# Value products placed between the loads of turned weights in the attention loop

## The chip, the cores and the metric

The kernel runs on one core of a Trainium2 chip. The metric is the device time of one execution in microseconds (us). Most executions of this kernel agree within 0.3%.

## The reference, cut to what matters

The program is a chain of four graph layers over 1250 nodes with 512 features and 40000 edges. The change touches the last of them, a graph transformer with two attention blocks:

```python
for l in range(2):
    q = ((x @ Wq[l].T + bq[l]) * scaling).reshape(n, 8, 64)
    k = (x @ Wk[l].T).reshape(n, 8, 64)
    v = (x @ Wv[l].T).reshape(n, 8, 64)
    scores = einsum('ehd,ehd->eh', q[tgt], k[srcidx])
    m = segment_max(scores, tgt, num_segments=n)
    p = exp(scores - m[tgt])
    s = segment_sum(p, tgt, num_segments=n)
    w = p / (s[tgt] + 1e-16)
    agg = segment_sum(w[:, :, None] * v[srcidx], tgt, num_segments=n)
    x = batchnorm(x + agg.reshape(n, 512) @ Wo[l].T + bo[l])
    ...   # feed forward and a second batch norm
```

The kernel computes it densely. A matrix prepared earlier, with an entry for each pair of target and source that says how near they are (how many edges join them, or that there are none), is added to the scores of all pairs, so that a pair without an edge gets weight zero. The division by `s` is done after the loop, on the sums.

## The kernel before, in words

The nodes are padded to 1280 = 10 tiles of 128 (`TILES`). In each of the two blocks, the function `attention` goes over the 10 tiles of targets and, in each tile, over 4 **pairs** of heads (`j`). That makes 40 pairs in a block and 80 in the program; the loop over tiles (`over_tiles`) is a hardware loop of two tiles an iteration, with the first and the last tiles written out. Everything is in fp32. For one pair:

- **score** (TensorE, L1936): 6 products of 64 rows, head by head, put 2 x 1280 scores of 128 targets in five PSUM banks (`ps_s`).
- **mask** (VectorE, L2024): one instruction a head adds the nearness, writes `s` (128 x 1280) and keeps the extreme of each row in `low`.
- **raise** (ScalarE, L1987): one exponential a head, in place in `s`, with a read of the row sum behind it.
- **turn** (TensorE, L1951): 20 transposes of 128 x 128 in 5 **loads** of 4. A load fills one PSUM bank (`ps_t`, two banks taken in turn) and holds two chunks of sources for both heads. This text calls them T0 to T4.
- **copy** (ScalarE, L1998): one instruction a load brings it from `ps_t` to `pt` in SBUF. Load l may be turned only when the copy of load l - 2 has freed its bank: the wait on `turned_out` in `turn`.
- **mix** (TensorE, L1965): the value products. For each of 10 chunks of sources, two products (one a head) with 64 columns of `vr` as weights and 128 columns of `pt` as moving data, added up in `ps_o`. The two heads write different halves of the partitions. The two chunks of load l are called M0 to M4 here. M(l) waits for the copy of load l.
- **write** (VectorE, L2030): copies `ps_o` to `qt`.

The order on each engine is that of the text. TensorE does, in a step, the scores of the next pair and then the turns and the value products of this pair: S, T0 T1 T2 T3 T4, M0 M1 M2 M3 M4. ScalarE does the five copies of this pair and then the two exponentials of the next. VectorE masks the next pair and then writes this one. An fp32 product is recorded as two MATMULs (20 value products are 40 records), a transpose as one.

Of the kernel before, what the change touches and what calls it, by code (L numbers as in the profile page):

```python
# [21 lines left out]
P = 128  # L22
NODES, EDGES, D = 1250, 40000, 512

TILES = -(-NODES // P)
# [110 lines left out]
def over_tiles(engine, step, ahead, behind):  # L136
    in_turn(engine, step, ahead, behind, 2, TILES, 1)
# [1704 lines left out]
def attention(k, signals, layer, qt, kt, vr, sums, loaded, loads):  # L1842
# [3 lines left out]
    nc = k.nc  # L1846
    with ExitStack() as ctx:
# [3 lines left out]
        def sb(name, shape, dt=F32):  # L1851
            return ctx.enter_context(nc.sbuf_tensor(f"{name}_{names}", shape, dt))

        pairs_a_tile, loads_a_pair = HEADS // 2, 2 * TILES // 4
        near_by = [sb(f"near_by{b}", [P, COLS]) for b in range(2)]
        q = [sb(f"q{b}", [P, pairs_a_tile, P]) for b in range(2)]
        s = [[sb(f"s{b}{hh}", [P, COLS]) for hh in range(2)] for b in range(2)]
# [5 lines left out]
        shared_bank, scored, masked, raised = signals.shared_bank, signals.scored, signals.masked, signals.raised  # L1863
        turned, turned_out = signals.turned, signals.turned_out
        mixed, written = signals.mixed, signals.written
# [3 lines left out]
        ps_t = [k.psum[:, 5 + b] for b in range(2)]  # L1869
# [4 lines left out]
        def pairs(step):  # L1874

            def tile(near):
                for j in range(pairs_a_tile):
                    step(lambda d: (near((j + d) // pairs_a_tile), (j + d) % pairs_a_tile))
            return tile

        with nc.Block() as block:
            @block.sync
            def _(sp):
                def fetch(near):
                    n = near(1)
                    if n.exists():
                        if n.reaches(2):

                            sp.wait_ge(masked, (tiles0 + n.g - 1) * HEADS)
                        sp.dma_start(near_by[n.two][:], k.by_target_d[:, bass.ds(n.g * COLS, COLS)]  # L1890
                                     ).then_inc(near_in[n.two], 16)
                    if near(0).fixed and near(0).g == 1:

                        for out, in_ in loads:
                            sp.dma_start(out, in_).then_inc(loaded, 16)

                over_tiles(sp, fetch, 1, 0)
# [21 lines left out]
            @block.tensor  # L1919
            def _(pe):  # L1920
                def score(n, j):
                    e = (tiles0 + n.g) * pairs_a_tile + j
                    if j == 0:
                        pe.wait_ge(q_in, tiles0 + n.g + 1)
                    if n.reaches(1) or j >= 1:

                        pe.wait_ge(masked, 2 * e)
                    for at in range(3):

                        for hh in range(2):  # L1930
                            if at == 2 and hh == 0:

                                pe.wait_ge(shared_bank, e + 1)
                            c0, cw = chunks[hh][at]
                            rows = slice(DH * hh, DH * hh + DH)
                            last = nc.tensor.matmul(ps_s[:, hh * COLS + c0:hh * COLS + c0 + cw], q[n.two][rows, j],  # L1936
                                                    kt[rows, j, c0:c0 + cw], start=True, stop=True)
                            if at == 0 and hh == 1:
                                last.then_inc(shared_bank, 1)
                    last.then_inc(scored, 1)  # L1940

                def turn(n, j):
                    e = (tiles0 + n.g) * pairs_a_tile + j
                    pe.wait_ge(raised, 2 * e + 2)
                    for l in range(loads_a_pair):
                        if n.reaches(1) or j * loads_a_pair + l >= 2:

                            pe.wait_ge(turned_out, e * loads_a_pair + l - 1)
                        for i in range(4):
                            c0 = (2 * l + i // 2) * P  # L1950
                            last = nc.tensor.transpose(ps_t[(j + l) % 2][:, i * P:(i + 1) * P],  # L1951
                                                       s[j % 2][i % 2][:, c0:c0 + P], k.ident[:])
                        last.then_inc(turned, 1)

                def mix(n, j):
                    e = (tiles0 + n.g) * pairs_a_tile + j
                    if n.reaches(1) or j >= 1:

                        pe.wait_ge(written, e)
                    for c in range(TILES):  # L1960
                        if c % 2 == 0:
                            pe.wait_ge(turned_out, e * loads_a_pair + c // 2 + 1)
                        for hh in range(2):
                            h0 = (2 * j + hh) * DH
                            last = nc.tensor.matmul(ps_o[hh * DH:hh * DH + DH], vr[:, c, h0:h0 + DH], pt[:, c, hh],  # L1965
                                                    start=c == 0, stop=c == TILES - 1)
                    last.then_inc(mixed, 1)

                def step(pair):
                    if pair(1)[0].exists():  # L1970
                        score(*pair(1))
                    if pair(0)[0].exists():
                        turn(*pair(0))
                        mix(*pair(0))

                over_tiles(pe, pairs(step), 1, 0)

            @block.scalar
# [254 lines left out]
```

## Time and profile before

| | us |
|---|---|
| median of three runs | 4505.43 (4504.4 to 4509.54) |
| the profiled execution | 4505.65 |
| its span, first to last instruction | 4503.9 |
| attention loop, first block | about 3476 to 3808 of the span |
| attention loop, second block | about 4020 to 4352 of the span |
| one pair of heads in the hardware loop | 7.95 |
| TensorE busy | 3717.0 (83%) |

The two loops together take some 660 us, 15% of the span. The rest of the program (sorting, the graph layers before, the dense products) isn't touched. A timeline row gives the start, the time from the start of its first to the end of its last instruction, the engine, the line, the data and how many instructions are merged in it. MATMULs overlap one another, so their pace is read from start to start and not from their durations.

### The profile page before, as it was taken

How to read it: one execution, taken by the hardware profiler on the slowest of the kernel's cores; microseconds unless marked ns; L12 is line 12 of the kernel's file. 1: busy time of each engine (PE TensorE's matmuls, PEld its weight loads, DVE VectorE, ACT ScalarE, POOL GpSimd, SP SyncE). 2: the span in 40 equal slices, each digit the busy share in tenths (PEclk: the TensorE clock that was granted, in tenths of full speed). 3: DMA queues.
4: the chain of work that ended last, by engine and by line, in shares of the span. 5: the costliest groups of instructions: out<-in, count | busy, mean ns of one | idle time of the engine just before them, and what ended most of it. 6: DMA issues, size and time to landing. Idle time of an engine off the chain costs nothing. (4 is left out here: it accounts for less than half of the span.)

```text
span 4503.9 us, 69272 instructions
## 1 busy us (share of the span) xinstructions
PE 3717.0 (83%) x18818; PEld 2182.8 (48%) x18819; DVE 2655.2 (59%) x5781; ACT 1880.6 (42%) x3959; POOL 2020.2 (45%) x2320
## 2 busy tenths in 40 slices
PE   6899936659964899987888888884889998799984
PEld 4566612225523677763333333333444776447762
DVE  6344427860034699987999999994331434314345
ACT  1011117750001466655666666661111665126641
POOL 1888889960000566647888888880000000000000
PEclk9999969999986799998999999997999999899997
DMA  4333333220000677875444444442200100000000
GB/s 114 80 78 79 79 113 98 75 103 0 0 3 28 193 232 231 231 178 168 141 139 140 138 135 141 139 123 103 86 0 12 47 23 7 19 12 25 19 6 23
DMA packets 374759, 400.87 MB, mean 89 GB/s; under 512 B 180421, under 2 KB 275969, under 8 KB 374374
## 3 DMA queue, kind: packets, MB, share of 16 engines
q1 hardware_dynamic: 280690, 197.48, 15.3%
q0 software_dynamic: 76288, 183.66, 14.6%
q10 hardware_dynamic: 17652, 18.05, 1.2%
q8 instruction: 77, 1.26, 0.1%
q14 instruction: 52, 0.43, 0.0%
HBM read 328.32 MB, written 70.38 MB: 89 GB/s over the span
## 5 line engine op out<-in xcount | busy, mean ns | idle before, releaser
L294 PE MATMUL psum<-other_hot,attr_parts 125*96 125x512 bf16 (+1 forms) x2880 | 525.7, 346 | 58.6 <-DVE other_hot L358 58.6
L274 POOL DMA_INDIRECT records<-stage,index x320 | 432.3, 1351 | 195.2 <-issue 195.2
L1516 PE MATMUL psum<-mix,stack 128*128 128x512 bf16 x1408 | 367.9, 384 | 146.3 <-DVE weights L1609 122.9
L1575 ACT ACTIVATE second<-vz,rec_m 128x128 f32<-128x128 f32 x1056 | 347.0, 391 | 331.9 <-POOL vz L1491 331.9
L294 PEld LDWEIGHTS psum<-other_hot,attr_parts 125*96 125x96 bf16 x2880 | 342.3, 124 | 241.0 <-DVE attr_parts L352 36.9
L1469 POOL DMA_INDIRECT xsrc<-xs_d,rec_m x352 | 398.8, 1133 | 125.6 <-issue 52.6
L1167 POOL DMA_INDIRECT source<-p_d,rec_h x352 | 336.8, 957 | 174.8 <-issue 90.4
L533 PE MATMUL psum<-other_wide,key_hot 128*128 128x512 bf16 (+1 forms) x1056 | 210.8, 351 | 183.6 <-POOL key_hot L493 181.2
L1528 PE MATMUL psum<-message,mhot 128*128 128x512 f32 x704 | 360.0, 593 | 1.6 <-DVE message L1621 1.6
L2024 DVE CUSTOM_DVE_ANT_0 s<-psum,near_by 128x1280 f32<-128x1280 f32 x160 | 232.2, 1489 | 186.7 <-PE psum L1936 177.5
L1516 PEld LDWEIGHTS psum<-mix,stack 128*128 128x128 bf16 x1408 | 109.8, 98 | 433.2 <-DVE weights L1609 318.5
L1479 POOL TENSOR_SCALAR mhot<-lane,rec_m 128x128 f32<-128x128 f16 x352 | 308.2, 876 | 13.4
L1998 ACT ACTIVATE pt<-psum 128x512 f32<-128x512 f32 x400 | 221.7, 595 | 203.7 <-PE psum L1951 203.7
L1913 POOL COPY q<-qt 128x512 f32 (+1 forms) x20 | 12.1, 609 | 654.4 <-POOLq L605 650.9
L1531 PE MATMUL psum<-second,mhot 128*128 128x384 f32 x704 | 284.7, 486 | 1.3 <-ACT second L1575 1.3
L1904 POOL COPY sums<-summed 128x8 f32 (+1 forms) x20 | 3.8, 190 | 625.5 <-ACT s L1987 625.5
L493 POOL TENSOR_SCALAR key_hot<-lane,record 128x128 bf16<-128x128 f16 x352 | 274.3, 797 | 0.0
L1951 PE MATMUL psum<-ident,s 128*128 128x128 f32 x1600 | 232.1, 284 | 39.8 <-ACT pt L1998 37.7
L533 PEld LDWEIGHTS psum<-other_wide,key_hot 128*128 128x128 bf16 x1056 | 97.8, 99 | 296.5 <-issue 120.9
L1609 DVE TENSOR_TENSOR weights<-left,psum 128x512 f32<-128x512 f32 x352 | 238.2, 677 | 0.0
L1194 PE MATMUL psum<-p_parts,hot_t 128*128 x1056 | 218.0, 330 | 7.1 <-DVE prod L1337 5.4
L1951 PEld LDWEIGHTS psum<-ident,s 128*128 128x128 f32 x1600 | 169.7, 141 | 110.7 <-ACT pt L1998 75.5
(295 smaller groups left out, 7485.7 us busy)
## 6 DMA issues: line engine op xcount, KB each, us to landing
record<-records SPq DMA_DIRECT2D x88, 272.0 KB, 2.7
rec_h<-records SPq DMA_DIRECT2D x88, 272.0 KB, 3.8
rec_m<-records SPq DMA_DIRECT2D x88, 272.0 KB, 3.0
stack_d<-parts SPq DMA_DIRECT2D x352, 64.0 KB
stack<-stack_d SPq DMA_DIRECT2D x352, 64.0 KB
stage<-in_edge_attr SPq DMA_DIRECT2D x20, 750.0 KB
near_by<-by_target_d SPq DMA_DIRECT2D x20, 640.0 KB, 3.9
w<-in_L_gnn_W SPq DMA_DIRECT2D x4, 2048.0 KB
```

Of the source, the lines that this page charges most:

```text
L274: nc.gpsimd.indirect_dma_start(k.records[:, :], bass.IndirectOffsetOnAxis(ap=index[b][:, f:f + 1], axis=0), stage[b][:, f, :], None).then_ ...
L294: mm = nc.tensor.matmul(ps_sums[:, c0:c0 + cw], parts[n.two][:, j, f], hot[f][:, c0:c0 + cw], start=n.fixed and n.g == 0 and f == 0 and j ...
L493: last = nc.gpsimd.tensor_scalar(key_hot[n.two][:, t], k.lane[:], record[n.slot][:, t, C_KEY:C_KEY + 1], None, ALU.is_equal)
L533: last = nc.tensor.matmul(ps[n.two][:, c, 0:cw], key_hot[n.two][:, t], other_hot[t][:, c0:c0 + cw], start=t == 0, stop=t == SUB - 1)
L1167: nc.gpsimd.indirect_dma_start(source[n.slot][:, t, :], None, k.p1_d[:, :], bass.IndirectOffsetOnAxis(ap=record[n.slot][:, t, C_OTHER:C_OT ...
L1469: nc.gpsimd.indirect_dma_start(source[n.slot][:, t, :], None, k.xs_d[:, :], bass.IndirectOffsetOnAxis(ap=record[n.slot][:, t, C_OTHER:C_OT ...
L1479: nc.gpsimd.tensor_scalar(hot[n.two][:, t], k.lane[:], record[n.slot][:, t, C_KEY:C_KEY + 1], None, ALU.is_equal).then_inc(hot_ready, 1)
L1516: last = nc.tensor.matmul(ps[t % 2].rearrange("p q u -> p (q u)"), stack[n.slot][:, t // 2, kind, (t % 2) * P:(t % 2 + 1) * P], k.mix[:, k ...
L1528: nc.tensor.matmul(ps_sum[n.two], hot[n.two][:, t], message[t][:].rearrange("p q u -> p (q u)"), start=t == 0, stop=False)
L1531: nc.tensor.matmul(ps_sum[n.two][:, P:D], hot[n.two][:, t], second[t][:].rearrange("p q u -> p (q u)"), start=False, stop=t == SUB - 1).th ...
L1575: last = nc.scalar.activation(second[t][:, m], vz[t % 2][:], ACT.Copy, scale=record[n.slot][:, t, SH + 1 + m:SH + 2 + m])
L1951: last = nc.tensor.transpose(ps_t[(j + l) % 2][:, i * P:(i + 1) * P], s[j % 2][i % 2][:, c0:c0 + P], k.ident[:])
```

## The change

Only the program of TensorE in `attention` changes. `turn` and `mix` are split so that each does one load l. A step now issues T0, T1, T2, M0, T3, M1, T4, M2, M3, M4: the value products of a load stand two loads behind its turns. Each load's wait on `turned_out` stays at that load, for the turns and for the value products. The wait on `raised` stands at load 0 of the turns, the wait on `written` at load 0 of the value products, and `mixed` is signalled behind load 4. No instruction is added or removed, and the programs of the other engines are the same apart from line numbers.

```diff
-                def turn(n, j):
+                def turn(n, j, l):
                     e = (tiles0 + n.g) * pairs_a_tile + j
-                    pe.wait_ge(raised, 2 * e + 2)
-                    for l in range(loads_a_pair):
-                        if n.reaches(1) or j * loads_a_pair + l >= 2:
-                            pe.wait_ge(turned_out, e * loads_a_pair + l - 1)
-                        for i in range(4):
...
+                    if l == 0:
+                        pe.wait_ge(raised, 2 * e + 2)
+                    if n.reaches(1) or j * loads_a_pair + l >= 2:
+                        pe.wait_ge(turned_out, e * loads_a_pair + l - 1)
+                    for i in range(4):
...
-                def mix(n, j):
+                def mix(n, j, l):
                     e = (tiles0 + n.g) * pairs_a_tile + j
-                    if n.reaches(1) or j >= 1:
+                    if l == 0 and (n.reaches(1) or j >= 1):
                         pe.wait_ge(written, e)
-                    for c in range(TILES):
-                        if c % 2 == 0:
-                            pe.wait_ge(turned_out, e * loads_a_pair + c // 2 + 1)
+                    pe.wait_ge(turned_out, e * loads_a_pair + l + 1)
+                    for c in (2 * l, 2 * l + 1):
...
-                    last.then_inc(mixed, 1)
+                    if l == loads_a_pair - 1:
+                        last.then_inc(mixed, 1)
...
-                        turn(*pair(0))
-                        mix(*pair(0))
+                        for l in range(loads_a_pair + 2):
+                            if l < loads_a_pair:
+                                turn(*pair(0), l)
+                            if l >= 2:
+                                mix(*pair(0), l - 2)
```

TensorE's order through one pair, before (-) and in the change (+). `psum<-kt,q` are scores, `psum<-ident,s` turns, `psum<-pt,vr` value products; the sizes are those of the result, partitions by columns:

```order
 L1936 MATMUL psum<-kt,q_11 128x256
 L1936 MATMUL psum<-kt,q_11 128x512
-L1951 MATMUL psum<-ident,s_11 128x128 x20
-L1965 MATMUL psum<-pt,vr 64x128 x20
+L1951 MATMUL psum<-ident,s_11 128x128 x12
+L1964 MATMUL psum<-pt,vr 64x128 x4
+L1951 MATMUL psum<-ident,s_11 128x128 x4
+L1964 MATMUL psum<-pt,vr 64x128 x4
+L1951 MATMUL psum<-ident,s_11 128x128 x4
+L1964 MATMUL psum<-pt,vr 64x128 x12
 L1936 MATMUL psum<-kt,q_11 128x512
```

The 20 turns and 20 value products were two runs; now they are six, and the engine goes from turns to value products three times in a pair (once before) and back twice (never before).

TensorE before, from T4 to M1 of one pair, with the waits (`s00_11` and `s01_11` are the scores of the two heads of the pair, `pt_11` the turned weights, `vr0` the values):

```order
L1951 MATMUL psum<-ident,s00_11 128x128 [waits turned_out]
L1951 MATMUL psum<-ident,s01_11 128x128
L1951 MATMUL psum<-ident,s00_11 128x128
L1951 MATMUL psum<-ident,s01_11 128x128
L1965 MATMUL psum<-pt_11,vr0 64x128 [waits turned_out,written]
L1965 MATMUL psum<-pt_11,vr0 64x128 x3
L1965 MATMUL psum<-pt_11,vr0 64x128 [waits turned_out]
L1965 MATMUL psum<-pt_11,vr0 64x128 x3
```

Turns end before value products start. TensorE in the change, from T2 to M1 of the same pair:

```order
L1951 MATMUL psum<-ident,s00_11 128x128 [waits turned_out]
L1951 MATMUL psum<-ident,s01_11 128x128
L1951 MATMUL psum<-ident,s00_11 128x128
L1951 MATMUL psum<-ident,s01_11 128x128
L1964 MATMUL psum<-pt_11,vr0 64x128 [waits turned_out,written]
L1964 MATMUL psum<-pt_11,vr0 64x128 x3
L1951 MATMUL psum<-ident,s00_11 128x128 [waits turned_out]
L1951 MATMUL psum<-ident,s01_11 128x128
L1951 MATMUL psum<-ident,s00_11 128x128
L1951 MATMUL psum<-ident,s01_11 128x128
L1964 MATMUL psum<-pt_11,vr0 64x128 [waits turned_out]
L1964 MATMUL psum<-pt_11,vr0 64x128 x3
```

T3 now has M0 ahead of it; the wait of M0 is for the same copy as that of T2, and the wait of M1 for the same as that of T3.

## Rows read from the trace of the kernel before

**Rows 1.** The page: engines, and the TensorE clock by fortieths of the span.
```profile
PE 3717.0 (83%) x18818; PEld 2182.8 (48%) x18819; DVE 2655.2 (59%) x5781; ACT 1880.6 (42%) x3959; POOL 2020.2 (45%) x2320
...
PEclk9999969999986799998999999997999999899997
```

**Rows 2.** Busy time of each engine by stretch, then clock and DMA: the two loops.
```profile
3476.00:3808.00 332.00, 303.23 (x2880) 229.99 (x2880) 131.67 (x203) 219.43 (x361) 7.65 (x20) 0.99 0.09 30
4020.00:4352.00 332.00, 304.47 (x2884) 229.99 (x2882) 129.76 (x204) 219.70 (x361) 7.88 (x20) 0.99 0.07 21
```

**Rows 3.** Timeline of one pair: start, length, engine, line, data, count, idle before.
```profile
3605.47 2.42 PE L1936 MATMUL psum<-kt,q 64*128 64x512 f32 x12
3605.69 0.29 DVE L2030 COPY qt<-psum 128x128 f32 x1 [2.56 <-PE psum L1965]
...
3607.82 1.09 PE L1951 MATMUL psum<-ident,s 128*128 128x128 f32 x8
3608.19 1.49 DVE L2024 CUSTOM_DVE_ANT_0 s<-psum,near_by 128x1280 f32<-128x1280 f32 x1 [2.20 <-PE psum L1936]
3608.51 1.09 ACT L1998 ACTIVATE pt<-psum 128x512 f32<-128x512 f32 x2 [1.99 <-PE psum L1951]
...
3609.16 1.15 PE L1951 MATMUL psum<-ident,s 128*128 128x128 f32 x8 [0.25 <-ACT pt L1998]
...
3609.85 1.09 ACT L1998 ACTIVATE pt<-psum 128x512 f32<-128x512 f32 x2 [0.26 <-PE psum L1951]
...
3610.50 0.66 PE L1951 MATMUL psum<-ident,s 128*128 128x128 f32 x4 [0.20 <-ACT pt L1998]
...
3611.09 2.40 PE L1965 MATMUL psum<-pt,vr 128*64 128x128 f32 x40
3611.19 0.60 ACT L1998 ACTIVATE pt<-psum 128x512 f32<-128x512 f32 x1 [0.26 <-PE psum L1951]
3611.69 1.35 ACT L1987 ACTIVATE s<-s,low 128x1280 f32<-128x1280 f32 x1
...
3613.42 2.42 PE L1936 MATMUL psum<-kt,q 64*128 64x512 f32 x12
3613.65 0.29 DVE L2030 COPY qt<-psum 128x128 f32 x1 [2.55 <-PE psum L1965]
3614.28 0.19 ACT L1987 ACTIVATION_READ_ACCUMULATOR s<-s,low 128x1 f32 x1
```

**Rows 4.** Groups by line over the whole span: busy, mean ns, idle before and releaser.
```profile
L1951 PE MATMUL psum<-ident,s 128*128 128x128 f32 x1600 | 232.1, 284 | 39.8 <-ACT pt L1998 37.7
...
L1951 PEld LDWEIGHTS psum<-ident,s 128*128 128x128 f32 x1600 | 169.7, 141 | 110.7 <-ACT pt L1998 75.5
```

**Rows 5.** TensorE timeline in narrow windows: single instructions within and between the runs.
```profile
3608.53 0.38 PE L1951 MATMUL psum<-ident,s 128*128 128x128 f32 x2
...
3610.03 0.27 PE L1951 MATMUL psum<-ident,s 128*128 128x128 f32 x1
...
3610.88 0.27 PE L1951 MATMUL psum<-ident,s 128*128 128x128 f32 x1
...
3615.77 0.44 PE L1951 MATMUL psum<-ident,s 128*128 128x128 f32 x2
```

**Rows 6.** TensorE timeline elsewhere: products of 128 rows, then one row, then 128.
```profile
1238.23 1.02 PE L807 MATMUL psum<-w,h 128*128 128x512 f32 x2
...
1238.66 0.59 PE L807 MATMUL psum<-w,h 128*128 128x512 f32 x1
...
1239.18 1.12 PE L807 MATMUL psum<-b,ones_row 1*128 1x512 f32 x2
1240.23 1.12 PE L807 MATMUL psum<-w,h 128*128 128x512 f32 x2
```

More of the change, by code:

```diff
@@ L1940, in score @@
                     last.then_inc(scored, 1)
-                def turn(n, j):
+                def turn(n, j, l):
                     e = (tiles0 + n.g) * pairs_a_tile + j
-                    pe.wait_ge(raised, 2 * e + 2)
-                    for l in range(loads_a_pair):
-                        if n.reaches(1) or j * loads_a_pair + l >= 2:
-                            pe.wait_ge(turned_out, e * loads_a_pair + l - 1)
-                        for i in range(4):
[L1950 to L1953, printed above, removed]
-                def mix(n, j):
+                    if l == 0:
[3 more added lines that the diff above has]
+                    for i in range(4):
+                        c0 = (2 * l + i // 2) * P
+                        last = nc.tensor.transpose(ps_t[(j + l) % 2][:, i * P:(i + 1) * P],
+                                                   s[j % 2][i % 2][:, c0:c0 + P], k.ident[:])
+                    last.then_inc(turned, 1)
+                def mix(n, j, l):
                     e = (tiles0 + n.g) * pairs_a_tile + j
-                    if n.reaches(1) or j >= 1:
+                    if l == 0 and (n.reaches(1) or j >= 1):
                         pe.wait_ge(written, e)
-                    for c in range(TILES):
-                        if c % 2 == 0:
-                            pe.wait_ge(turned_out, e * loads_a_pair + c // 2 + 1)
+                    pe.wait_ge(turned_out, e * loads_a_pair + l + 1)
+                    for c in (2 * l, 2 * l + 1):
                         for hh in range(2):
```

## The prediction

> **What bounds the kernel now.** I read the page first, for where the touched code lies, then the two loops by stretch, then the timeline of one pair, and last single instructions at the seams between two kinds of work. TensorE is busy for 83% of the span [rows 1]. In the loops it is busy for 303 and 304 of 332 us, ScalarE for 219 and VectorE for about 130, at a clock of 0.99, the full 2.4 GHz nearly throughout [rows 2]. The timeline says how the 7.95 us of a pair are made up on TensorE, from start to start [rows 3]: scores 2.35 (3605.47 to 3607.82), T0 and T1 1.34, T2 and T3 1.34, T4 0.59, value products 2.33 (3611.09 to 3613.42). There is no hole but the two waits for ScalarE's copies, 0.25 ahead of T2 and 0.20 ahead of T4. Over the 80 pairs they add up to 37.7 us [rows 4], which is 80 x (0.25 + 0.20) and a little more at the ends. So TensorE's own queue sets the period, and what the change is worth is what it does to that queue.
>
> The marked waits understate it, because a MATMUL still drains while the next one could start. The pace within a run is 0.109 us from start to start: two turns together last 0.38, one lasts 0.27 [rows 5], and the eight of T0 and T1 agree. From the last turn of T3 (3610.03) to the first of T4 (3610.50) it is 0.47 [rows 3, 5], so this wait costs 0.47 - 0.11 = 0.36. A run that starts without weights loaded ahead also makes its second instruction late: at 3615.77 two turns last 0.44, so they start 0.17 apart, 0.055 over the pace [rows 5]. I call this the refill.
>
> **What goes away.** Counted from the start of T0, copy 2 starts at 3609.85 - 3607.82 = 2.03 and ends at 2.63, and it will do so in the change too. With M0 behind T2 and M1 behind T3, T4 comes at about 3.7 (below). The wait ahead of T4 goes: 0.36, and its refill, 0.055. T3 was also just late enough to have a refill of its own: the copies 0 and 1 run from 3608.51 to 3609.60, and T3 waits for the second. A turn starts 0.045 after the copy that it waits for (copy 0 ends at 3608.51 + 0.60 = 3609.11, T2 starts at 3609.16), so T3 starts at 3609.65, right at the pace but with its weights not loaded ahead (the 1.15 of T2 and T3 against 1.09 of T0 and T1 [rows 3]). That is another 0.055. Together 0.47 us a pair. The wait ahead of T2 (0.25 marked) stays, since nothing is put ahead of T2.
>
> **What comes.** The question is whether TensorE can go back and forth between the two kinds of work for nothing. The trace shows the seam T4 to M0 once a pair: the last turn starts at 3610.88 and the first value product at 3611.09 [rows 3, 5], 0.203 before rounding, where the pace is 0.109. Value products to scores: the forty records last 2.40, so the last one starts at 3611.09 + 2.40 - 0.27 = 3613.22, and the scores start at 3613.42, 0.20 again [rows 3]. Both seams change how much of the array is in use: turns use 128 rows by 128 columns, value products 128 by 64 (two products side by side), scores 64 by 128. Far from here, where nothing waits for a semaphore, products of 128 rows start 1238.66 - 1238.23 = 0.43 apart, the step to a product of one row takes 1239.18 - 1238.66 = 0.52, and the step back to 128 rows takes 1240.23 - (1239.18 + 1.12 - 0.59) = 0.52 [rows 6]. So a change of form costs 0.09 in either direction, and it isn't the waits at the seam that cost it. Behind it comes the refill: the forty records have 20 steps and 19 intervals in 2.40 - 0.27 = 2.13, against 19 x 0.109 = 2.07, so 0.05 more. One seam costs 0.094 + 0.051 = 0.145.
>
> The Trainium skill has a rule on this, in "TensorEngine Tiling (Array Packing)", section Tiling Modes, Key Properties: changing the tiling mode, not merely the tile within a mode, drains the TensorE. By that rule each of the four new seams costs as those of the trace do, and the gain of the change is eaten; the trace agrees with it at the three kinds of seam named above (0.20, 0.20, 0.52), and has no seam from value products back to turns.
>
> The change has seven seams a pair where there were three: four more, 4 x 0.145 = 0.58. The two heads' products start 0.007 apart and a step back to turns is counted from the second, which adds 0.014 in all. The sum for a pair: +0.58 + 0.014 - 0.47 = **+0.12 to +0.13 us**. A walk through the pair, from the start of T0, gives the same. T2's last turn starts at 1.73, as before. M0 starts at 1.93 and its last product at 2.315; T3 2.52 to 2.90; M1 3.10 to 3.49; T4 3.69 to 4.07; M2 to M4 4.27 to 5.53; scores at 5.73, where they start at 3613.42 - 3607.82 = 5.60 now. That is +0.13. The scores themselves are unchanged, 2.35, so the period becomes 8.08.
>
> **Does any other engine come to matter?** ScalarE: copy 4 started 0.31 after T4's last turn (3611.19 against 3610.88), so it starts at 4.38 in the pair instead of 3.37, 1.0 later. The exponentials follow as now, so they end at 3614.47 - 3607.82 + 1.0 = 7.66 in the pair [rows 3], and the next T0, which waits for them, is due at 8.08. The slack of 1.3 shrinks to 0.4, but stays. M4 waits for copy 4, which ends at 4.38 + 0.60 = 4.98, and its weights are due at about 5.09: a slack of 0.1 less the signal's 0.045. Copy 3 starts by 3.2 and is needed at 4.7. VectorE: `mask` runs from 0.37 to 3.4 in the pair and `write` once the value products are through, both with time to spare; M0's wait on `written` was met at 3605.98, before T0 began. GpSimd and the DMAs don't see the change. The first and the last tiles are written out and run the same order, so all 80 pairs count.
>
> 80 x 0.129 = 10.3 us. On the profiled execution, 4505.65 with a span of 4503.9, that gives 4515.9; on the median of 4505.43, which I take, **4515.7 us**, +0.23%. About 0.2%, 9.0 us, is what a measurement of this kernel can tell from no change, so the forecast lies just over that line.
>
> **Rivals.**
> 1. *The step from value products back to turns costs less than the others.* This is the one seam of the change that no row shows. The nearest row, from value products to scores, also leaves the 64-column form and costs 0.20, which speaks against it. If the two steps back cost only the refill, they save 2 x 0.094 = 0.19, the pair comes to -0.06, and the kernel to 4505.4 - 4.7 = 4500.7. If they cost nothing at all, 2 x 0.145 = 0.29 is saved and the pair comes to -0.16: 4492.5, -0.29%. The sign turns where a step back costs less than 0.145 - 0.065 = 0.08.
 Over the four new seams that is 0.28 more and the pair at +0.41, 4538; over the two steps back alone it is 0.14 more and the pair at +0.27, 4527. I give it weight because an effect that the rows lack is as likely to be dear as cheap.
> 3. *The seams cost nothing and the 0.09 belongs to the waits that stand there.* M0 has two waits, and each run of scores or turns starts with one. Then only the gain is left: 80 x 0.47 = 37.6, 4467.8, -0.8%. Rows 6 speak against it, and so do T1 and M1 to M4, which wait too and start at the pace.
> 4. *The change doesn't take the wait away.* It can't well be: the copies run in 0.6 and start 0.3 behind their turns, and M0 and M1 take 0.6 each with their seams. If it happened, the pair would be at +0.6 - 0.06, 4548.
>
> **How the numbers follow.** The forecast has 0.64 of the chance, spread over 4511 to 4520 as the seams' sizes vary by 0.015 each. Rival 1 has 0.17, half of it near 4500 and half near 4492. Rival 2 has 0.13, rival 3 0.04, rival 4 0.02. The range from 4499 to 4527 leaves out rivals 3 and 4, the cheap half of rival 1 and part of rival 2, under 0.2 in all. Faster by over 0.2%: 0.09 from rival 1 and 0.04 from rival 3, 0.13. Slower by over 0.2%: 0.44 from the forecast, 0.13 and 0.02 from rivals 2 and 4, 0.59. Within 0.2%: the remaining 0.20 of the forecast and 0.08 of rival 1, 0.28.
>
> **What would show it.** In the timeline of a pair, the period should be 8.08, T2 should keep its wait of 0.25, and T4 should have no wait for a copy. The six runs of turns and value products should follow each other at 0.20 from the last start of one to the first of the next. The row of groups for turns should show some 20 us behind ScalarE in place of 37.7. Steps back to turns at 0.11 would mean rival 1, at 0.27 rival 2. A wait of T0 for the exponentials, or of M4 for copy 4, would mean that I took ScalarE's slack for larger than it is.

## The result, and the profile after

The changed kernel takes 4520.24 us (median of 7 runs, 4515.03 to 4521.86) where the kernel before takes 4505.33 (7 runs, 4503.52 to 4509.54). The ratio is 1.0028, with a 95% interval of 1.0019 to 1.0038: slower by 14.9 us at the medians, where 10.3 were forecast. The interval is as wide as 9 to 17 us, so the times alone can't tell 14.9 from 10.3; what can is the trace. The profiled execution has a span of 4516.3 us against 4503.9.

The timeline of the changed kernel, TensorE alone, one pair of heads in the hardware loop (columns as in [rows 3], of which these are the counterpart; turns are L1951, value products now L1964):

```profile
3616.03 1.09 PE L1951 MATMUL psum<-ident,s 128*128 128x128 f32 x8
3617.38 0.66 PE L1951 MATMUL psum<-ident,s 128*128 128x128 f32 x4 [0.25 <-ACT pt L2002]
3617.96 0.66 PE L1964 MATMUL psum<-pt,vr 128*64 128x128 f32 x8
3618.55 0.66 PE L1951 MATMUL psum<-ident,s 128*128 128x128 f32 x4
3619.14 0.66 PE L1964 MATMUL psum<-pt,vr 128*64 128x128 f32 x8
3619.72 0.65 PE L1951 MATMUL psum<-ident,s 128*128 128x128 f32 x4
3620.31 1.53 PE L1964 MATMUL psum<-pt,vr 128*64 128x128 f32 x24
3621.77 2.42 PE L1936 MATMUL psum<-kt,q 64*128 64x512 f32 x12
3624.12 0.44 PE L1951 MATMUL psum<-ident,s 128*128 128x128 f32 x2
```

The pair takes 3624.12 - 3616.03 = 8.09 us, against 7.95 before. T2 still waits 0.25 for copy 0; T3 (3618.55) and T4 (3619.72) have no wait any more. But every short run of four turns or of four value products (eight records) now needs 0.59 from its start to the start of the next run, where four steps at the pace of 0.109 are 0.44. From M0 to T3, the seam that no row of before showed: M0's last record starts at 3617.96 + 0.66 - 0.27 = 3618.35 and T3 at 3618.55, so it costs 0.20 from start to start like the others.

The page's group of the turns, which answers to the first row of [rows 4]:

```profile
L1951 PE MATMUL psum<-ident,s 128*128 128x128 f32 x1600 | 247.3, 286 | 25.7 <-ACT pt L2002 21.8
```

The wait for copies fell from 37.7 to 21.8 us: 80 waits of 0.25 and a little more are left. This is 16 us of waiting gone in a kernel that became 15 us slower.

Where the time came from: the first block's loop, from its first score to the first transpose behind it, went from 331.75 to 339.46 us, and the second's from 331.46 to 339.23. Together 15.5 us, so the difference lies in the two loops, and the other stretches came out 3 us shorter in this execution than in that of before. In the two loops the 38 periods from the first T0 to that of the pair before the last carry 5.2 us and 5.3 us, 0.138 a period. From that T0 to the first transpose behind the loop it is 2.6 us more in each block (17.0 before, 19.6 now), and the stretch ahead of the first T0 is 0.1 shorter. The timeline of TensorE at the end of the first block, before:

```profile
3794.53 2.40 PE L1965 MATMUL psum<-pt,vr 128*64 128x128 f32 x40
3797.97 1.09 PE L1951 MATMUL psum<-ident,s 128*128 128x128 f32 x8 [1.04 <-ACT s L1987]
3799.37 1.15 PE L1951 MATMUL psum<-ident,s 128*128 128x128 f32 x8 [0.31 <-ACT pt L1998]
3800.72 0.66 PE L1951 MATMUL psum<-ident,s 128*128 128x128 f32 x4 [0.20 <-ACT pt L1998]
3801.30 2.40 PE L1965 MATMUL psum<-pt,vr 128*64 128x128 f32 x40
```

and in the changed kernel:

```profile
3798.79 1.53 PE L1964 MATMUL psum<-pt,vr 128*64 128x128 f32 x24
3802.23 1.09 PE L1951 MATMUL psum<-ident,s 128*128 128x128 f32 x8 [1.91 <-ACT s L1991]
3803.63 0.65 PE L1951 MATMUL psum<-ident,s 128*128 128x128 f32 x4 [0.31 <-ACT pt L2002]
3804.22 1.12 PE L1964 MATMUL psum<-pt,vr 128*64 128x128 f32 x8
3805.27 1.12 PE L1951 MATMUL psum<-ident,s 128*128 128x128 f32 x4
3806.32 1.12 PE L1964 MATMUL psum<-pt,vr 128*64 128x128 f32 x8
3807.37 0.74 PE L1951 MATMUL psum<-ident,s 128*128 128x128 f32 x4
3808.04 1.53 PE L1964 MATMUL psum<-pt,vr 128*64 128x128 f32 x24
```

No scores follow the pair before the last, since there is no next pair to score. So the last turns wait openly for the last exponentials: 1.04 marked before, 1.91 after, 0.87 more, because T4 of the pair ahead comes later and takes copy 4 and the exponentials with it. Then three runs in the middle of the last pair take 1.05 each instead of 0.59. The windows show why (columns: stretch, length, busy time of PE, PEld, DVE, ACT, POOL, granted clock, DMA share, GB/s). First the last pair of the first block before:

```profile
3798.00:3803.50 5.50, 4.99 (x60) 4.24 (x60) 0.00 (x0) 2.77 (x5) 0.19 (x1) 1.00 0.01 3
```

and in the changed kernel, first block (two stretches) and second:

```profile
3802.20:3804.20 2.00, 1.66 (x12) 1.27 (x12) 0.00 (x0) 1.08 (x2) 0.19 (x1) 0.99 0.00 0
3804.30:3807.50 3.20, 3.20 (x21) 2.21 (x22) 0.00 (x0) 1.19 (x2) 0.00 (x0) 0.50 0.02 5
4357.30:4360.30 3.00, 3.00 (x16) 2.05 (x16) 0.00 (x0) 0.93 (x2) 0.00 (x0) 0.50 0.03 5
```

After that wait TensorE ran on at its full clock, for 2.0 us in the first block and 1.4 us in the second, and was then granted 0.50 of it, 1.2 GHz, for some 3.4 us in both. In the kernel before, the last pair stayed at 1.00, in both blocks. The pair's own work went from 5.46 us (3797.97 to the last product at 3803.43) to 7.07. Of the 1.6 more, 0.13 is the seams, so about 1.5 is the clock. With 0.13 for the seams of the pair ahead and 0.87 for the wait, this makes up the 2.6.

### The profile page after: what moved, and what is told of

It is laid out like the page before. It is cut to its first block and busy times, and to the rows that moved or that the text cites. A ratio compares the mean times of both kernels' runs of the same rounds, so it can differ in the third digit from the quotient of the medians.

```text
span 4516.3 us, 69186 instructions
## 1 busy us (share of the span) xinstructions
PE 3734.8 (83%) x18732; PEld 2181.3 (48%) x18819; DVE 2654.6 (59%) x5781; ACT 1888.5 (42%) x3959; POOL 2018.3 (45%) x2320
## 3 DMA queue, kind: packets, MB, share of 16 engines
q0 software_dynamic: 76288, 183.66, 14.9%
## 5 line engine op out<-in xcount | busy, mean ns | idle before, releaser
L1516 PE MATMUL psum<-mix,stack 128*128 128x512 bf16 x1344 | 358.0, 385 | 152.9 <-DVE weights L1609 129.1
L1951 PE MATMUL psum<-ident,s 128*128 128x128 f32 x1600 | 247.3, 286 | 25.7 <-ACT pt L2002 21.8
L1964 PE MATMUL psum<-pt,vr 128*64 128x128 f32 x3200 | 229.2, 281 | 0.0
```

Of the source, the lines that this page charges most:

```text
L1516: last = nc.tensor.matmul(ps[t % 2].rearrange("p q u -> p (q u)"), stack[n.slot][:, t // 2, kind, (t % 2) * P:(t % 2 + 1) * P], k.mix[:, k ...
```

## The experiments

Two theories stood against each other for the steady pair. **Seams**: a change of the array's form costs 0.145 us wherever it stands, in both directions, and four new seams outweigh 0.47 us of waits and refills. **Waits or alternation**: the 0.09 at the seams belongs to the semaphore waits that stand there, or interleaving as such is what costs. The first four kernels tell these apart and were run beside each other on one chip, where the kernel before took 4502.2 us (21 runs). Below, the kernels with their own order put it in place of the loop over l in `step`.

**Half of the seams.**

```diff
-                        for l in range(loads_a_pair + 2):
-                            if l < loads_a_pair:
-                                turn(*pair(0), l)
-                            if l >= 2:
-                                mix(*pair(0), l - 2)
+                        for what, l in ((turn, 0), (turn, 1), (turn, 2), (turn, 3), (mix, 0), (turn, 4), (mix, 1), (mix, 2), (mix, 3), (mix, 4)):
+                            what(*pair(0), l)
```

> Order T0 T1 T2 T3 M0 T4 M1 M2 M3 M4: only the load whose turn waited (T4) gets value products ahead of it. Two new seams a pair instead of four. Seam theory (a change between the 128x128 and the 128x64 form costs 0.094 from start to start and 0.051 behind it, in both directions): the wait ahead of T4 and its refill go, 0.36 + 0.055 = 0.415, two seams come, 0.29 + 0.007, so a pair takes 7.95 - 0.12 = 7.84 us and the kernel about 78 x 0.115 less, plus about 0.3 in each block where the last pair waits for the exponentials: 4497. Rival (interleaving as such costs, whatever the number of seams, through the queue or through memory contention): no faster than before, 4505 or more.

Measured: 4492.52 us (11 runs), ratio 0.998 (0.9971 to 0.9989), faster by 9.7 us at the medians. The 4497 expected was reckoned from 4505.33 and meant 8.3 less, so the difference fits. TensorE's timeline of this kernel:

```profile
3615.56 1.09 PE L1951 MATMUL psum<-ident,s 128*128 128x128 f32 x8
3616.90 1.15 PE L1951 MATMUL psum<-ident,s 128*128 128x128 f32 x8 [0.25 <-ACT pt L1999]
3617.98 0.66 PE L1964 MATMUL psum<-pt,vr 128*64 128x128 f32 x8
3618.57 0.66 PE L1951 MATMUL psum<-ident,s 128*128 128x128 f32 x4
3619.15 1.97 PE L1964 MATMUL psum<-pt,vr 128*64 128x128 f32 x32
3621.05 2.42 PE L1936 MATMUL psum<-kt,q 64*128 64x512 f32 x12
3623.40 1.09 PE L1951 MATMUL psum<-ident,s 128*128 128x128 f32 x8
```

3623.40 - 3615.56 = 7.84 us a pair, as the seam theory has it to the digit. Interleaving as such isn't what costs: the same idea with two new seams in place of four changes the sign. The end of the block grew by only 0.2 us here (17.2 from the last turns that follow scores to the first transpose behind the loop, 17.0 before, 19.6 in the change).

**The same order without a change of form.** In the order of the change and in the old order alike, each chunk's two products of 64 columns are made one of 128:

```diff
-                        for hh in range(2):
-                            h0 = (2 * j + hh) * DH
-                            last = nc.tensor.matmul(ps_o[hh * DH:hh * DH + DH], vr[:, c, h0:h0 + DH], pt[:, c, hh],
-                                                    start=c == 0, stop=c == TILES - 1)
+                        h0 = 2 * j * DH
+                        last = nc.tensor.matmul(ps_o, vr[:, c, h0:h0 + 2 * DH], pt[:, c, 0],
+                                                start=c == 0, stop=c == TILES - 1)
```

Both heads' values are then weighted with the first head's weights, so the second head's weights are left out of the computation. The number of steps of 0.109 us stays, and the records of the value products are half as many, 20 in place of 40.

> The order of the change, but the value products of a chunk are one product with 128 columns of weights instead of two side by side with 64 columns. It has the same count of steps of 0.109 us and the same waits, but no change of form between turns and value products. It leaves out the second head's weights, so the sums are not the attention's. Seam theory: the five seams between turns and value products go at 0.11 from start to start, T4 has no wait, a pair takes 7.33 us and the kernel about 4457. Rival (the cost belongs to the semaphore waits or to the alternation itself): seams stay at 0.20 and the pair at about 8.09, the kernel near 4519.

> The order of the kernel before with the value products in the same full form as in the run beside it. It leaves out the second head's weights as well. Seam theory: only the seam T4 to M0 goes, a pair takes 7.95 - 0.15 = 7.80 us, the kernel 4493, and the difference to the run beside it, 0.47 us a pair, is what the interleaving is worth where it costs no seams. Rival (the waits that the interleaving hides are worth nothing): the two runs take the same time.

Measured: 4461.49 us in the order of the change (4 runs, ratio 0.9906, 0.9891 to 0.9922), where 4457 was expected, and 4494.85 in the old order (10 runs, 0.9983, 0.9973 to 0.9992), where 4493 was. TensorE's timeline of the first:

```profile
3618.52 1.09 PE L1951 MATMUL psum<-ident,s 128*128 128x128 f32 x8
3619.86 0.66 PE L1951 MATMUL psum<-ident,s 128*128 128x128 f32 x4 [0.25 <-ACT pt L2001]
3620.36 0.61 PE L1963 MATMUL psum<-pt,vr 128*128 128x128 f32 x4
3620.80 0.60 PE L1951 MATMUL psum<-ident,s 128*128 128x128 f32 x4
3621.24 0.61 PE L1963 MATMUL psum<-pt,vr 128*128 128x128 f32 x4
3621.69 0.60 PE L1951 MATMUL psum<-ident,s 128*128 128x128 f32 x4
3622.12 1.56 PE L1963 MATMUL psum<-pt,vr 128*128 128x128 f32 x12
3623.62 2.42 PE L1936 MATMUL psum<-kt,q 64*128 64x512 f32 x12
3625.97 1.09 PE L1951 MATMUL psum<-ident,s 128*128 128x128 f32 x8
```

With the same order and the same waits, a run of four takes 0.44 to the next, four steps at the pace with nothing for the seam, where it takes 0.59 in the change. So the semaphore waits at the starts of the runs cost nothing, and the change of form costs all of it. That there are fewer records doesn't explain this: the turns are the same 20 instructions in both kernels, and in the full form the step between them and the value products is 0.11 in both directions. The weight loads differ at the same places. In the change, the first load of T3 starts together with T3's first turn, at 3618.55, and so it is at each of the new seams. In the full form it starts 0.11 ahead of the turn (3621.58 for T4 at 3621.69), and within a run it is ahead by about as much. The pair takes 7.45 us, and 7.86 in the old order: the interleaving is worth 0.41 where it needs no change of form. Both periods came out above the forecasts (7.33 and 7.80). These products start 0.112 apart instead of 0.109, which is 0.05 over 20 of them. In the order of the change the last run has one step of 0.17 in it, in front of M4. The trace puts it down to copy 4: the copy ends at 3622.92 (it starts at 3622.32 and takes 0.60), and M4's first weight load starts at 3622.97, 0.17 after the load ahead of it. The prediction had a slack of under 0.1 there.

**Two more seams.** M0 and T3 are each cut in half and alternate: T2, M0 (first chunk), T3 (first two), M0 (second chunk), T3 (last two), M1, T4, M2, M3, M4.

```diff
...
+                        turn(*pair(0), 2)
+                        mix(*pair(0), 0, (0,))
+                        turn(*pair(0), 3, (0, 1))
+                        mix(*pair(0), 0, (1,))
+                        turn(*pair(0), 3, (2, 3))
+                        mix(*pair(0), 1)
...
```

> The order of the change with M0 and T3 each split in half: T2, first chunk of M0, first half of T3, second chunk of M0, second half of T3, M1, and on as in the change. Nine seams a pair instead of seven, no other work, no wait gained. Seam theory: 2 x 0.145 + 0.007 = 0.30 more, so a pair takes 8.39 us, and the kernel 24 us more than the change, 4544. Rival (seams are cheap and the change loses by something that happens once a pair): the pair stays within 0.1 of 8.09.

Measured: 4538.94 us (4 runs, ratio 1.0083, 1.0068 to 1.0098), where 4544 was expected. TensorE's timeline of this kernel, at its cut runs and at the start of the next pair:

```profile
3616.50 1.10 PE L1951 MATMUL psum<-ident,s 128*128 128x128 f32 x8
...
3618.43 0.44 PE L1966 MATMUL psum<-pt,vr 128*64 128x128 f32 x4
3618.80 0.44 PE L1951 MATMUL psum<-ident,s 128*128 128x128 f32 x2
...
3624.89 1.09 PE L1951 MATMUL psum<-ident,s 128*128 128x128 f32 x8
```

8.39 us a pair, as forecast. The expected 4544 was reckoned from the change's 4520 beside a kernel before that was 3 us slower than here, which is 3 of the 5 us. With the two kernels above, a pair takes 7.84, 8.09 and 8.39 us with five, seven and nine seams. The last two seams added 0.30 and hid nothing. Those between five and seven added 0.25; they hid T3's refill of 0.055, and without it they are 0.30 too.

**The end of the block.** The next three kernels ran on one chip, where the kernel before took 4502.61 us (15 runs). First the change itself, to compare with:

> The changed kernel once more, on the same chip as the two runs beside it. 1.0028 of the kernel before, about 8.09 us a pair, 19.6 us from the last turns that follow scores to the first transpose behind the loop.

Measured: 4518.62 us (6 runs), ratio 1.0034 (1.0021 to 1.0046), 8.09 us a pair and 19.6 us at the end of a block. Then the change with the old order in the last two pairs of a block:

```diff
-                        for l in range(loads_a_pair + 2):
+                        n, j = pair(0)
+                        ends = n.fixed and n.g == TILES - 1 and j >= 2
+                        apart = loads_a_pair if ends else 2
+                        for l in range(loads_a_pair + apart):
                             if l < loads_a_pair:
-                                turn(*pair(0), l)
-                            if l >= 2:
-                                mix(*pair(0), l - 2)
+                                turn(n, j, l)
+                            if l >= apart:
+                                mix(n, j, l - apart)
```

> The change, with the old order (all turns, then all value products) in the last two pairs of each block. Theory of the end: T4 of the pair before the last comes 1.0 us later in the change, with it the last exponentials, and no scores stand there to cover them, so TensorE waits 2.2 us for them instead of 1.3 and then runs some 3.4 us at the half clock. With the old order there, the stretch from the last turns that follow scores to the first transpose behind the loop falls from 19.6 to 17.0 us, the stretch at half clock goes, and the kernel is 5.2 us below the change on this chip. Rival (the rest of the loss is spread over all pairs or lies outside the loop): less than 2 us below the change.

Measured: 4512.11 us (10 runs), ratio 1.002 (1.0011 to 1.003), 6.5 us below the change, where 5.2 was expected. TensorE's timeline at the end of the first block:

```profile
3797.13 2.40 PE L1964 MATMUL psum<-pt,vr 128*64 128x128 f32 x40
3800.57 1.09 PE L1951 MATMUL psum<-ident,s 128*128 128x128 f32 x8 [1.04 <-ACT s L1994]
```

The wait is 1.04 again, the end of each block takes 17.0 us, and there is no stretch at half clock in the last pair. The steady pairs are unchanged at 8.09. Since the two intervals overlap, it is the trace and not the times alone that carries this: 2.6 us at each end are back. The edit undoes the late T4 and the seams of the last pair together. So it shows that the interleaved order at the end costs the 2.6 us, and doesn't tell whether the clock fell for the longer wait or for the seams behind it.

**A version that uses the seams for more.** If a seam costs 0.145 and the waits for copies cost 0.36 (ahead of T4) and 0.41 (ahead of T2: T1's last turn starts at 3608.53 + 0.11 = 3608.64 [rows 5] and T2 at 3609.16, 0.52 less the pace), each with a refill behind, it pays to cover both waits, and only these. The diff shows TensorE and ScalarE; the last two pairs of a block keep T4 ahead of M0, and VectorE writes a pair out between the two masks of a later one:

```diff
+                    if pair(0)[0].exists():
+                        turn(*pair(0), 0)
+                        turn(*pair(0), 1)
+                    if pair(-1)[0].exists():
+                        mix(*pair(-1), 4)
+                    if pair(0)[0].exists():
+                        n, j = pair(0)
+                        turn(n, j, 2)
+                        turn(n, j, 3)
...
+                            mix(n, j, 0)
+                            turn(n, j, 4)
+                        for l in (1, 2, 3):
+                            mix(n, j, l)
...
-                        if l == 0 and (n.reaches(1) or j >= 1):
+                        if l == 4 and (n.reaches(1) or j >= 1):
                             act.wait_ge(mixed, e)
```

> A version that uses the seams better: the value products of the last load, M4, stand behind T1 of the next pair, where TensorE waits for the first copy, and M0 stands between T3 and T4: S T0 T1 M4' T2 T3 M0 T4 M1 M2 M3 (in the last two pairs of a block T4 stands ahead of M0). The copy of load 4 alone waits for M4 of the pair before, and VectorE writes a pair out between the two masks of the pair after the next. Seven seams a pair as in the change, but both waits for copies are covered: seam theory gives scores at 5.27 after T0, 7.62 us a pair and the kernel 27 us below the kernel before, about 4476. Rival (ScalarE's or VectorE's chain ends last instead): the exponentials or the masks are not done when TensorE wants them, and the pair takes 7.8 or more.

Measured: 4474.62 us (5 runs), ratio 0.9948 (0.9934 to 0.9961), 28 us below the kernel before and 44 below the change. TensorE's timeline of one pair:

```profile
3606.82 1.09 PE L1951 MATMUL psum<-ident,s 128*128 128x128 f32 x8
3607.84 0.66 PE L1964 MATMUL psum<-pt,vr 128*64 128x128 f32 x8
3608.43 1.09 PE L1951 MATMUL psum<-ident,s 128*128 128x128 f32 x8
3609.45 0.66 PE L1964 MATMUL psum<-pt,vr 128*64 128x128 f32 x8
3610.04 0.66 PE L1951 MATMUL psum<-ident,s 128*128 128x128 f32 x4
3610.63 1.53 PE L1964 MATMUL psum<-pt,vr 128*64 128x128 f32 x24
3612.09 2.42 PE L1936 MATMUL psum<-kt,q 64*128 64x512 f32 x12
3614.44 1.10 PE L1951 MATMUL psum<-ident,s 128*128 128x128 f32 x8
```

It has as many seams a pair as the change, seven, and takes 7.62 us, as forecast. No row of it has a wait for a copy. TensorE's queue still sets the period, so what differs from the change is what the seams are spent on: the change spends two of its four on M0 ahead of T3, where the wait was worth one refill of 0.055, and leaves the dearest wait, ahead of T2, uncovered.

## Why the prediction came out as it did

- **The bound.** TensorE's own queue sets the period in the steady pair: shown. Every order that was tried moved the period by the sum of its seams, its waits and its pace, with no hole for another engine except the step of 0.17 in the full form. The walk through the pair held as well: M0, T3, M1, T4, M2 and the scores were forecast at 1.93, 2.52, 3.10, 3.69, 4.27 and 5.73 from the start of T0 and came within 0.01 of that.
- **What goes.** Wait and refill of T4 and refill of T3, 0.47: the mark at T4 is gone, and in the full form, where no seam stands there, T3 and T4 have no late second step (0.60 for four turns). The two full-form kernels differ by 0.41, and the late step of M4 (0.17 in place of 0.11) makes up the other 0.06.
- **What comes.** Four seams at 0.145: shown, with 0.20 from start to start in both directions. The seam back to turns, which no row of before had, costs what the row from value products to scores costs. Rival 1 (a cheaper step back) and rival 2 (a dearer one) both fall. Rival 3 (the waits own the 0.09) falls by the full form. Rival 4 (the wait doesn't go) falls by the timeline.
- **The drain.** "TensorEngine Tiling (Array Packing)" of the Trainium skill, section Tiling Modes, Key Properties, says that a change of mode drains the engine. The runs agree that each change has a price: 0.20 from start to start with a change of form, 0.11 without one, in the same order with the same waits. That the engine is then empty no run shows: a MATMUL is recorded with 0.27, so the next one starts 0.07 before the recorded end of the last.
- **The period.** 8.08 forecast, 8.09 measured. The 76 steady periods came out 10.5 us longer, where the forecast has 10.3 for all 80 pairs.
- **The total.** The measured 4520.24 lies in the range of 4499 to 4527, just above the 4511 to 4520 over which the forecast itself was spread.
- **The step that missed.** It is "The slack of 1.3 shrinks to 0.4, but stays", taken together with "The first and the last tiles are written out and run the same order, so all 80 pairs count". In the steady pair the slack stays. In the last pair of each block there is none, since the 2.35 us of scores that make it aren't there: TensorE waited 1.3 us for the exponentials before the change already, and each tenth that T4 is late adds to that wait. I had worked out that the exponentials come 1.0 us later, and did not ask where nothing covers them. The longer wait cost 0.87 us a block and the clock that fell behind it about 1.5. Of the 2.6 us at the end of a block, the seams' 0.26 were in the forecast and these 2.4 were not. Twice that is 4.7 us, which is what lies between the forecast of 10.3 and the measured 14.9. The trace of before has the open wait at the end of each block, so the longer wait could have been forecast; the fall of the clock could not be read there, since the last pairs of before kept theirs.

## What to carry to other kernels

Count the changes of array form in an interleaved order and price each at what the trace shows from start to start (here 0.145 us with the slow second step); move products into a wait only where the wait, read from start to start and not from its mark, is worth more than two of them. When a step moves later in a software pipeline, look for the iteration whose cover is missing, at the ends of the loop: a slack read from the steady state doesn't hold there.

## What the runs showed of the hardware

- A change of form costs the same whether it goes from 128 x 128 to 128 x 64, back, or on to 64 x 128: 0.20 from start to start in place of 0.11. Turns and value products pay 0.05 more at their second step.
- Behind a change of form the first weight load starts with its product; without one it starts 0.11 ahead (the change and the full-form kernel in its order).
- The marked wait of 0.20 ahead of T4 was worth 0.36 in the queue, and 0.415 with its refill.
- The granted clock fell to 0.50 for 3.4 us in the last pair of both blocks of the change, and did so in both blocks of its second trace, after TensorE had waited 2.2 us (1.91 marked). The wait alone doesn't explain it. The kernel with two more seams waited 1.91 marked in both blocks too; its clock fell in the first block and not in the second:

```profile
3810.60:3813.60 3.00, 3.00 (x16) 1.60 (x14) 0.00 (x0) 1.49 (x3) 0.00 (x0) 0.50 0.02 5
4373.30:4379.50 6.20, 5.83 (x60) 4.17 (x60) 0.01 (x1) 2.88 (x5) 0.19 (x1) 1.00 0.01 3
```

In the full-form kernel in the order of the change, the last pair came after a wait as long (1.97 marked) and kept its clock in both blocks, as the window of the first shows:

```profile
3775.00:3780.20 5.20, 4.88 (x40) 4.49 (x40) 0.00 (x0) 2.88 (x5) 0.19 (x1) 1.00 0.00 0
```

What tells these apart stays open. Where the wait was 1.53 marked or less (the kernel before and the four others, two blocks each), the clock of the last pair never fell.
